# A rank-16 product moved into two row groups of TensorE, with four 32x32 transposes on VectorE

**Profile.** One profiled execution on the slowest core, in us unless ns is written; L12 is line 12 of the kernel. 1 busy time (PEld: TensorE's weight loads), 2 busy tenths in 40 slices (PEclk: granted clock), 3 DMA queues, 4 the chain that ended last, 5 costly groups with the idle time before them and its releaser, 6 DMA issues.

```text
span 1710.1 us, 27512 instructions; the slowest of 8 cores (1707.7 to 1710.1 us)
## 1 busy us (share of the span) xinstructions
PE 1678.8 (98%) x8388; PEld 786.3 (46%) x8555; DVE 989.1 (58%) x1835; ACT 659.0 (39%) x859; POOL 315.4 (18%) x950
## 2 busy tenths in 40 slices
PE   6999999999999999999999999999999999999997
PEld 2544444444444444444444444444444444444443
DVE  3767775555413455555565666676666665554555
ACT  3643333333213343333343434444443343433351
POOL 0431111111000111121212222222222212111112
PEclk9999999999999999999999999999999999999999
DMA  9888889795231344554455565677654445434332
GB/s 297 275 225 231 213 232 250 208 256 149 63 105 35 70 99 130 134 127 123 122 141 121 127 175 134 187 208 216 174 126 118 123 123 124 116 94 109 98 89 84
DMA packets 347235, 257.69 MB, mean 151 GB/s; under 512 B 271633, under 2 KB 304785, under 8 KB 342994
## 3 DMA queue, kind: packets, MB, share of 16 engines
q1 hardware_dynamic: 301298, 177.52, 43.0%
q10 hardware_dynamic: 45792, 78.40, 13.7%
HBM read 122.70 MB, written 67.11 MB: 111 GB/s over the span
## 4 chain that ended last, share of the span: by engine, by line
PE 97%; DMA 1%; issue 1%; DVE 0%; ACT 0%; SPq 0%; ACTq 0%; POOL 0%; DVEq 0%; POOLq 0%
PE S L546 26%; PE O L568 26%; PE S L467 13%; PE F L600 12%; PE F L503 6%; PE O L503 6%; PE F L604 2%; DMA wst<-wk 1%; PE F L568 1%; PE F L489 1%; PE O L489 1%; PE X L580 1%; PE F L359 0%; PE O L359 0%; PE S L359 0%
## 5 line engine op out<-in xcount | busy, mean ns | idle before, releaser
L546 PE MATMUL S<-hT,Gq 128*128 128x512 bf16 (+3 forms) x2203 | 450.5, 360 | 1.9
L568 PE MATMUL O<-V,PT 128*128 128x512 bf16 x2012 | 449.8, 379 | 2.0
L1031 ACT ACTIVATE SA<-S,cq 128x512 f32<-128x512 f32 (+3 forms) x288 | 186.1, 651 | 504.9 <-PE S L546 480.7
L546 PEld LDWEIGHTS S<-hT,Gq 128*128 128x128 bf16 x2240 | 215.1, 98 | 237.6
L568 PEld LDWEIGHTS O<-V,PT 128*128 128x128 bf16 x2048 | 200.2, 98 | 242.0 <-issue 1.2
L467 PE MATMUL S<-hT,M 128*128 128x512 bf16 x1002 | 229.2, 379 | 1.2
L600 PE MATMUL F<-W,h2T 128*128 128x512 bf16 x936 | 214.4, 379 | 2.7 <-DVE xr L869 0.4
L809 DVE TENSOR_REDUCE st<-SA 128x1 f32<-128x512 f32 (+3 forms) x288 | 175.0, 633 | 64.0 <-ACT SA L1031 57.3
L1040 ACT ACTIVATE P<-SA,st 128x1280 bf16<-128x1280 f32 (+13 forms) x104 | 142.3, 1369 | 70.2 <-DVE st L818 64.5
L467 PEld LDWEIGHTS S<-hT,M 128*128 128x128 bf16 x1024 | 99.9, 98 | 119.6 <-issue 0.3
L978 ACT ACTIVATE h<-xr,stA 128x1024 bf16<-128x1024 f32 x56 | 69.4, 1240 | 219.1 <-DVE junk L744 207.9
(11 more groups left out here) (141 smaller groups left out, 1353.0 us busy)
## 6 DMA issues: line engine op xcount, KB each, us to landing
xr<-x SPq DMA_DIRECT2D x124, 512.0 KB, 4.7
y<-xr ACTq DMA_DIRECT2D x63, 512.0 KB, 2.7
Gq<-g_scr SPq DMA_DIRECT2D x63, 256.0 KB, 2.9
g_scr<-Gst ACTq DMA_DIRECT2D x60, 256.0 KB, 3.3
h_scr<-hT SPq DMA_DIRECT2D x8, 1024.0 KB, 7.8
v_scr<-V ACTq DMA_DIRECT2D x8, 1024.0 KB, 8.8
hT<-h_scr ACTq DMA_DIRECT2D x8, 1024.0 KB, 5.1
V<-v_scr ACTq DMA_DIRECT2D x8, 1024.0 KB, 7.0
```

The source lines that it names most:

```text
L546: mm = t.matmul(out=SR[(j + 2) % 3][:, 0:wd], lhsT=gq(i)[:, dc * 128:(dc + 1) * 128], rhs=hT[:, sl * 4096 + dc * 512:sl * 4096 + dc * 512 ...
L568: mm = t.matmul(out=values_pair(i)[:, hh * 512:(hh + 1) * 512], lhsT=PT[:, (i % 2) * 4096 + blk * 128:(i % 2) * 4096 + (blk + 1) * 128], r ...
L1031: s.activation(out=SA[:, c * 512:c * 512 + wd], in_=SR[(j + 2) % 3][:, 0:wd], func=AF.Abs, bias=cq[:, seq * 32 + tile:seq * 32 + tile + 1] ...
```

**Old kernel.**

- time, median of 3: 1711.96 us (1711.34 to 1712.19)
- profiled execution: its time / span of slowest core: 1711.67 / 1710.1 us
- spans of the 8 cores: 1707.7 to 1710.1 us
- granted TensorE clock, 8 cores: 0.997 to 0.999 of full speed
- TensorE (PE) busy: 1678.8 us, 98%
- VectorE (DVE) busy: 989.1 us, 58%
- ScalarE (ACT) busy: 659.0 us, 39%
- GpSimd (POOL) busy: 315.4 us, 18%
- chain that ended last: PE 97%; of it L604 2%, L600 12%

**Reference program.**

```python
def layer(x):                       # x: (16, 4096, 1024) float32
    x = x + layernorm(attention(layernorm(x)))
    x = x + layernorm(ffn(layernorm(x)))
    return x
def ffn(x, kernel, bias, a, b):
    w = simulate_quantize_int4(kernel)
    y = einsum('bsd,df->bsf', x, w) + bias
    lora = einsum('bsr,rf->bsf', einsum('bsd,dr->bsr', x, a), b)   # rank 16
    return y + lora
```

**Change tried.** VectorE makes four transposes of 32 partitions by 32 columns, each from another partition group of X onto partitions 0 to 31, next to each other in xq (32 x 128). Two operations then add the one in row 16 and write the 32 x 128 result to partitions 0 to 31 and 32 to 63 of xaT. The two matmuls with B4 run over 32 rows each, the first with the array's row group 0, the second with row group 32, each into its own bank as before. The mask for the block-diagonal form is gone, and xq is one buffer instead of two.

```diff
-    mo_h = nc.inline_tensor(np.concatenate([np.where(kk <= qq, 0.0, NEGBIG), (qq // 32 == kk // 32) | (qq == 16), qq == 16],
-                                           axis=1).astype(np.float32), "mo_h").ap()
+    mo_h = nc.inline_tensor(np.concatenate([np.where(kk <= qq, 0.0, NEGBIG), qq == 16], axis=1).astype(np.float32), "mo_h").ap()
...
-        mo = sb("mo_s", 257, F32)
-        mask, bmask, one16 = mo[:, 0:128], mo[:, 128:256], mo[:, 256:257]
-        xq = sb("xq", 2 * 32, F32)
+        mo = sb("mo_s", 129, F32)
+        mask, one16 = mo[:, 0:128], mo[:, 128:129]
+        xq = sb("xq", 128, F32, 32)
...
                 for hh in range(h0, h1):
-                    mm = t.matmul(out=ffn_bank(i, hh), lhsT=xaT[:, (i % 2) * 128:(i % 2 + 1) * 128],
-                                  rhs=B4[:, hh * 512:(hh + 1) * 512], start=False, stop=True)
+                    mm = t.matmul(out=ffn_bank(i, hh), lhsT=xaT[32 * hh:32 * hh + 32, (i % 2) * 128:(i % 2 + 1) * 128],
+                                  rhs=B4[32 * hh:32 * hh + 32, hh * 512:(hh + 1) * 512], start=False, stop=True,
+                                  tile_position=(32 * hh, 0))
...
         def xa_evac(v, i):
             v.wait_ge(xp_d, i + 1)
-            if i >= 2:
-                v.wait_ge(xa_ev, i - 1)
-            xt = xq[:, (i % 2) * 32:(i % 2 + 1) * 32]
-            v.transpose(out=xt, in_=X0[:, 0:32]).then_inc(xq_d, 1)
+            if i:
+                v.wait_ge(xa_ev, i)
+            for b in range(4):
+                r = v.transpose(out=xq[:, 32 * b:32 * b + 32], in_=X0[32 * b:32 * b + 32, 0:32])
+            r.then_inc(xq_d, 1)
             v.wait_ge(xq_d, i + 1)
             if i >= 2:
                 v.wait_ge(ff_d, i - 1)
-            v.scalar_tensor_tensor(out=xaT[:, (i % 2) * 128:(i % 2 + 1) * 128].rearrange("p (b j) -> p b j", b=4),
-                                   in0=xt.unsqueeze(1).to_broadcast([128, 4, 32]), scalar=one16,
-                                   in1=bmask.rearrange("p (b j) -> p b j", b=4), op0=ALU.add,
-                                   op1=ALU.mult).then_inc(xa_ev, 1)
+            for r0 in (0, 32):
+                r = v.tensor_scalar_add(out=xaT[r0:r0 + 32, (i % 2) * 128:(i % 2 + 1) * 128], in0=xq[:], scalar1=one16[0:32, :])
+            r.then_inc(xa_ev, 1)
```

**Forecast.** The prediction took TensorE to bound the stage: 1712.0 us less 13.5 for overlapping pairs gives 1698.5, and 6.4 for changes of array mode brings it to 1705 us. The range was 1697 to 1719 us.

**Outcome.** Slower: a run takes 0.55% more time than it did.

The changed kernel takes 1720.08 us (median; 1719.65 to 1726.83) against 1712.08 us before in the same runs: ratio 1.0055, 95% interval 1.0042 to 1.0068. It is slower by about 8 us. In the changed kernel the second product has no bias row (row 48 of B4 is zero), so the upper 512 columns go without the bias; no instruction more or less comes of that.

What follows compares the result with a forecast made beforehand.

Steps and rivals of the forecast that it cites:

- TensorE sets the pace, so what it issues less of comes off the end: Whole stage: TensorE is busy nearly all the time, its only wait 0.4 us, so saved product time shortens the kernel.
- The two products run side by side: Pair ending each FFN tile: two row groups and banks, about one product's time; 63 x 0.215 = 13.5 us saved.
- Changing the array's mode shows 0.1 us per tile: Whole array to row group and back: about 0.1 of 0.16 us normally hidden pipeline shows per tile, 6.4 us in all.
- The later xaT just arrives in time, and costs at most 1 us in the last tiles: VectorE's xaT, 0.8 to 0.9 us more per tile: just in time in the tile shown, maybe 1 us in the last four.
- The strongest way to slower: the switches paid in full, 1719 us: Both mode switches of each tile: hidden 0.16 us paid in full, 64 x 0.32 = 20.5 us against 13.5 won, ending at 1719.

**Why the prediction was wrong.**

Forecast were 1705 us, with a range of 1697 to 1719; measured 1720.08 us against 1712.08, ratio 1.0055 (1.0042 to 1.0068). The main cause: VectorE needs 0.91 us more per tile for xaT (four 32x32 transposes and two operations instead of one and one). TensorE, which had practically no wait before, then waits 4.3 us on every core for VectorE's results, and on some cores once more for a transfer that VectorE's delay holds back. With VectorE's new operations alone, the products running over the whole array as before, the ratio was 1.0069; with the products in row groups alone it was 0.9999.

Of the 15 us between forecast and result, nearly 7 are the change of array mode, taken too small (1711.76 us with the row groups alone, not 1705), and some 8 are VectorE, which the sum left out.

- **TensorE sets the pace, so what it issues less of comes off the end.** Right for the place. A kernel with both products in one row group, where they could not overlap, took 1725.1 us, against 1711.76 with overlap: 13.3 us, near the 13.5 us worked out from 63 pairs of 0.215 us.
- **The two products run side by side.** Right: the values follow 0.32 us after the pair's start, and 0.53 us when both products share a row group. The Trainium skill (TensorE: Matmul & The Clock Gate, Part 3: Packing small matmuls — row/col tiling) says that matmuls in different row groups overlap; the trace agrees, with 0.21 us gained per pair.
- **Changing the array's mode shows 0.1 us per tile.** This is the term of the sum that was mis-sized. The sum had 6.4 us for it, half of what it cost. It shows 0.10 us ahead of the pair (X to the pair 3.75 us instead of 3.65) and 0.10 us behind it (a pair in one row group takes 0.53 us, over the whole array 0.43), 0.2 us in all, which takes back the whole gain of 0.21. Before the change the weight load lay 0.22 us ahead of the pair's start; in row groups it begins with the pair. The Trainium skill (TensorEngine Tiling (Array Packing), Key Properties) says that a change of tiling mode drains TensorE; the traces agree in that it costs 0.2 us for going and coming back. How much of this is the drain and how much the later weight load no run separates.
- **The later xaT just arrives in time, and costs at most 1 us in the last tiles.** This is the step that failed, and it decided the sign. The cost per tile was read rightly (0.8 to 0.9 us; measured 0.91), the one tile looked at did have room, and the last tile did cost its 1.0 us of waiting and 0.4 us at the end. But it was one tile of 64, and VectorE's cost was not put into the sum at all. Where VectorE has row maxima or statistics in front of xaT it begins late: in one such tile xaT came at 1161.53 us instead of 1158.55, and TensorE waited 0.78 us. Four such waits before the last tile are 1.8 us, and three on the attention's residual, which VectorE also writes later, are 1.5 us. With one transpose in place of four, no wait on xaT was left, and the time was 1714.32 us.
- **What the forecast did not name at all: the transposed P.** VectorE's statistics for the second layer norm are later too. In one turn its output h, and with it the transfer of h2T, therefore leave 2.0 us later; the transfer that transposes P stands behind that one in SyncE's queue and loses its lead of 2.7 us on the 1 MB reload of V. It landed in 3.5 to 4.4 us on every core before and in 6.3 to 12.1 us after, and on the slowest core TensorE waited 2.6 us for it and then lost 1.7 us more at a granted clock of 0.50. With as much VectorE work put behind xaT, so that xaT itself was not later, the kernel still took 1725.07 us, one core waiting 11.4 us in that turn. This raises the slowest core from the 5 to 6 us that every core loses to the 8 us of the result. That the collision is with the reload is read from the order of issue in the traces; no run moved the reload, so it is not shown by an experiment, and why cores with the same lead differ stays open.
- **The strongest way to slower: the switches paid in full, 1719 us.** The number came close by luck, the reason was wrong: the switches cost about as much as the overlap gives (0.2 us per tile, not 0.32), and with the products in row groups alone the time stayed where it was.

**What to carry to other kernels.**

Two small products in row groups of the array really do overlap, but a pair of 512 columns between full-array matmuls here only earned back the change of mode (0.21 us against 0.2); whether more products per visit would pay, no run tried. When the helper engine's preparation gets longer, look at every tile's slack and not at one: an in-order engine that is 58% busy on average has turns in which it is already late, and what hangs on its later results is late with it, down to a transfer that stands in a queue behind another one. Judge each half of such a change alone before the two are put together.

**What the runs showed of the hardware that was not expected.**

A VectorE transpose of 32 partitions by 32 columns took 0.209 us (median), one of 128 partitions by 32 columns 0.216: a fourth of the partitions saves almost nothing, so four cost four times as much. A transposing transfer that was issued 2.7 us ahead of a 1 MB reload on another queue landed in 3.5 to 4.4 us on the eight cores; issued between 0.8 us ahead of it and 0.55 us behind it, in 6.3 to 12.1 us, and in one more kernel, 0.61 us ahead, in 20.8 us. With the same lead, cores differed by nearly a factor of two, and the slowest of the eight sets the time. After such a wait of 2.6 us the granted clock stood at 0.50 for 3.4 us on one core, and 18 products took 5.73 us instead of 4.05.
